# Attention stage of a fused graph network: the scores of two steps issued as one group, and logits made two steps ahead

### Which function is being tuned?

```python
q2 = (q @ wiq.T + biq).reshape(N, H, D).transpose(1, 0, 2)   # k2, v2 likewise
scores = jnp.einsum('hnd,hmd->hnm', q2, k2) * scale + mask[None]
attn = jax.nn.softmax(scores, axis=-1)
out = jnp.einsum('hnm,hmd->hnd', attn, v2)
out = out.transpose(1, 0, 2).reshape(N, OUT_F)
return out @ wo.T + bo
...
x = _layernorm(x + _L0(...)); x = _layernorm(x + _L1(...))
```

### What was edited?

At every even g the loop of TensorE now gives the scores of steps g+2 and g+3 one after the other, before the transposes; at odd g it gives none. They use the same four banks as before. VectorE makes the logits of step g+2 in iteration g, where it made those of g+1. Nothing else is edited.

```diff
@@ VectorE, main loop
-                if EARLY <= g + 1 < PAIRED:
-                    logits(g + 1)
+                if EARLY <= g + 2 < PAIRED:
+                    logits(g + 2)
                 if g - TURN < PAIRED:
                     take_pt_lo(g - TURN)
                 if EARLY <= g < PAIRED:
...
@@ TensorE, main loop
+                if g % 2 == 0 and EARLY <= g + 2 < PAIRED:
+                    scores(g + 2)
+                    scores(g + 3)
                 if g - TURN < PAIRED:
                     turn_p(g - TURN)
-                if EARLY <= g + 2 < PAIRED:
-                    scores(g + 2)
                 if 0 <= k < 4:
                     n_tile(k * UNIT, o_hi, o_lo, k * N, 1, k == 0, False)
                 if g >= WEIGH:
```

### Where does the old version spend its time?

How to read it: one execution, slowest core, us unless ns; L and a number is a source line. 1 busy time by engine, 2 the same in 40 slices (tenths; PEclk the granted TensorE clock), 3 DMA queues, 4 the chain that set the end, 5 groups by cost and what they waited for, 6 DMA issues and landing times.

```text
span 759.9 us, 10592 instructions
## 1 busy us (share of the span) xinstructions
PE 744.8 (98%) x3757; PEld 647.0 (85%) x3757; DVE 379.8 (50%) x800; ACT 296.1 (39%) x465; POOL 405.5 (53%) x267
## 2 busy tenths in 40 slices
PE   9999999999999999999999999999999999999994
PEld 6999999998777788787888888888888888888883
DVE  5699995446369937651232414232232414232975
ACT  6463434334459833642322322322322322324312
POOL 4147788874678843454445445445445445445941
PEclk9999999999999999999999999999999999999997
DMA  8975555456311256733332332332332332325302
GB/s 328 401 294 138 139 131 147 115 134 199 58 1 1 47 177 192 306 125 100 111 107 88 110 107 86 110 106 88 110 103 90 111 102 91 111 83 165 113 28 84
DMA packets 34327, 97.58 MB, mean 128 GB/s; under 512 B 12086, under 2 KB 12087, under 8 KB 33782
## 3 DMA queue, kind: packets, MB, share of 16 engines
q1 hardware_dynamic: 24336, 92.42, 35.4%
q0 software_dynamic: 9616, 4.61, 4.7%
q10 hardware_dynamic: 342, 0.13, 0.1%
HBM read 89.59 MB, written 7.55 MB: 128 GB/s over the span
## 4 chain that ended last, share of the span: by engine, by line
PE 66%; POOL 12%; DMA 11%; issue 6%; DVE 3%; ACT 1%; POOLq 0%; SPq 0%; ACTq 0%; DVEq 0%
PE bank L1200 18%; PE bank L1201 18%; PE bank L1202 18%; DMA count_table<-found,place_at 6%; POOL count_table L533 5%; PE bank L1473 5%; PE bank L1470 4%; POOL late_table L521 3%; POOL mask_table L509 3%; DMA raw<-weights 3%; DMA mask_table<-mask_value,place_at 2%; PE bank L1318 2%; PE bank L1304 1%; POOL w_lo L480 1%; PE bank L1437 1%
## 5 line engine op out<-in xcount | busy, mean ns | idle before, releaser
L480 POOL TENSOR_TENSOR w_lo<-raw,w_hi 128x1024 fp32r<-128x1024 f32 x86 | 213.7, 2488 | 215.1 <-ACT w_hi L627 182.2
L627 ACT ACTIVATE w_hi<-raw 128x1024 fp32r<-128x1024 f32 x104 | 110.0, 1058 | 205.0 <-PE bank L1202 196.3
L1202 PE MATMUL bank<-w_hi,mean_lo 128*128 128x512 f32 x378 | 148.4, 393 | 0.0
L1201 PE MATMUL bank<-w_lo,mean_hi 128*128 128x512 f32 x378 | 148.3, 392 | 0.0
L1200 PE MATMUL bank<-w_hi,mean_hi 128*128 128x512 f32 x378 | 147.1, 389 | 0.0
L1140 DVE TENSOR_TENSOR bank<-bank,rcount 128x384 f32<-128x384 f32 x64 | 36.3, 567 | 199.3 <-PE bank L1473 199.1
L533 POOL DMA_INDIRECT count_table<-found,place_at x51 | 85.9, 1684 | 46.5 <-DMA count_table<-found,place_at 38.5
L1202 PEld LDWEIGHTS bank<-w_hi,mean_lo 128*128 128x128 f32 x378 | 70.9, 188 | 14.9
L1200 PEld LDWEIGHTS bank<-w_hi,mean_hi 128*128 128x128 f32 x378 | 71.1, 188 | 13.4
L1201 PEld LDWEIGHTS bank<-w_lo,mean_hi 128*128 128x128 f32 x378 | 70.9, 188 | 13.6
L865 DVE TENSOR_TENSOR w_lo<-raw,w_hi 128x1024 fp32r<-128x1024 f32 x56 | 68.4, 1222 | 24.5 <-ACT w_hi L627 10.7
(11 more groups left out here) (215 smaller groups left out, 1400.6 us busy)
## 6 DMA issues: line engine op xcount, KB each, us to landing
raw<-weights SPq DMA_DIRECT2D x144, 512.0 KB, 3.4
count_table<-nothing SPq DMA_DIRECT2D x8, 576.0 KB, 10.4
a_hi<-count_table SPq DMA_DIRECT2D x1, 4608.0 KB, 14.7
keys_b<-key_row POOLq DMA_DIRECT2D x1, 1728.0 KB, 15.6
xt_raw<-x_t SPq DMA_DIRECT2D x4, 384.0 KB, 7.5
keys_a<-key_row POOLq DMA_DIRECT2D x1, 1536.0 KB, 8.6
x<-x_nat SPq DMA_DIRECT2D x1, 1536.0 KB, 6.5
out_dram<-result SPq DMA_DIRECT2D x6, 256.0 KB, 2.0
```

The source lines that it names most:

```text
L480: g.tensor_tensor(w_lo[:, s], raw[:, s], w_hi[:, s], ALU.subtract).then_inc(lo_split, 1)
L627: a.activation(w_hi[:, s], raw[:, s], ACT.Copy).then_inc(hi_split, 1)
L1201: mm(dst, l_hi, r_lo, start=False, stop=False)
L1202: return mm(dst, l_lo, r_hi, start=False, stop=stop)
```

### How fast was the old version?

| | |
|---|---|
| time, median of 3 runs | 760.39 us (760.3 to 760.7) |
| profiled execution | 761.67 us |
| its span | 759.9 us |
| TensorE matmul busy | 744.8 us, 98% |
| VectorE busy | 379.8 us, 50% |
| ScalarE busy | 296.1 us, 39% |
| GpSimd busy | 405.5 us, 53% |
| granted TensorE clock, mean | 0.995 of full |
| `scores` matmuls (L1304) | from 184.7 to 261.7 us, 24 steps |
| `turn_p` transposes (L1318) | from 214.5 to 283.3 us, 24 steps |

### What happened to the run time?

New time over old: 1.0036, so close to no change.

The change made the kernel slower: 763.32 us (763.07 to 764.54, 7 runs) against 760.79 us (760.3 to 761.78, 7 runs) of the kernel before beside it. The ratio is 1.0036, 95% interval 1.0026 to 1.0047. The profiled execution has a span of 761.8 us against 759.9 us, at the same granted clock (0.995).

The account below looks back on a forecast made before the run. TensorE, never resting in the attention loop, was taken as the bound: at most 3.8 us of shape changes saved, capped at about 1.8 us by VectorE and ScalarE, about 1.5 us kept. 760.4 - 1.5 = 758.9 us, range 757.3 to 760.9.

Parts of the forecast that it names:

- the logits two steps ahead: VectorE's logits in the attention loop: making them two steps ahead mostly keeps the second scores' banks free in time; no size given.
- A change of array shape: TensorE between transposes, scores and full-height work: weight loads idle 0.17 and 0.25 us; pairing saves about 0.42 us per two steps.
- what happens in the loop reaches the end: After the attention loop TensorE runs without waits, so the gain there, about 1.5 us, should reach the end.
- the ceiling: Attention loop: VectorE and ScalarE can follow a loop at most 5 to 6% shorter, about 1.8 us over roughly 33 us.
- fed unevenly: Transposes follow two score groups at even iterations, none at odd, feeding ScalarE and VectorE unevenly; some of the gain is lost.
- The slow way that was named: Even iterations' later transposes idle ScalarE 0.3 us more per two steps, loop 2.7 us longer, near 762.4 us; slower: chance 0.17.

### Why was the prediction wrong?

The forecast was 758.9 us, a small gain, in a range of 757.3 to 760.9 us; 763.32 us was measured.

**What the cause is.** The change gives the scores in pairs ahead of the transposes, and this takes TensorE work out of the stretches in which ScalarE and VectorE finish what TensorE needs next. From an even step's transposes to the odd step's it leaves 1.77 us where some 2.6 us were, and at every step the weighing follows the transposes at once, without the 0.72 us of scores between. Two duties of the side engines no longer fit: VectorE's 1.22 us weight splits, which stand in its list ahead of the logits and the low halves, and the emptying of the one weighing bank at each change of head pair (ScalarE 0.58 us, then VectorE 0.60 us, begun only when ScalarE is through with the exponentials and VectorE with its low halves). TensorE's weight loads waited 7.8 us for VectorE's products in the loop, where they waited 2.1 us (gaps at changes of array shape left out). Six steps of the changed loop took 17.41 us against 16.12 us before, 1.29 us more; with the splits cut to 32 columns in both kernels 16.34 against 15.68 us, 0.66 us more; with splits and emptying cut in both 15.30 against 15.66 us, 0.36 us less. Six steps taken four iterations later give 1.65 us more, 0.68 us more and 0.29 us less. That turn of sign, with the order of the work left as it is, shows the cause. These are distances in one trace of each kernel; the times of the runs scatter too much to show it. It isn't whole either: three saved pairs of shape changes are worth some 1.2 us in six steps, and 0.36 us came through, mostly because the emptied bank was still waited for (0.69 us). Whether the logits two steps ahead cost something of their own wasn't tried; with both duties cut they don't keep the changed kernel from being ahead. (Over the whole loop the change cost 2.24 us.)

**What was right.** A change of array shape was said to cost 0.17 + 0.25 = 0.42 us, so that a pair of scores saves that much in two steps. Undisturbed pairs of iterations in the changed kernel are 4.80 us apart (scores at 236.76 and 241.56 us), against 5.24 us before (242.68 and 247.92 us): 0.44 us. Other undisturbed pairs before lie at 5.17 to 5.26 us, so it is about 0.4 us. The Trainium skill says under "TensorEngine Tiling (Array Packing)", Key Properties, that changing the tiling mode drains TensorE; the idle 0.17 and 0.25 us at the two changes agree with it. It was also right that what happens in the loop reaches the end: 2.24 us there, and 1.9 us on the span.

**The step that failed** was the ceiling: since VectorE was busy for 7.6 and ScalarE for 7.5 of 8 us, they were taken to be able to follow a loop up to 5 or 6% shorter, and 1.5 us was left of the gain. A busy share says how much work fits on average. What bound the loop was how long each engine's list, in its order, had between two hand-overs. TensorE was full before because each of these chains ended in time or nearly so. In the changed kernel VectorE had 6.98 and 7.23 us of work in windows where it had 7.6 us before: it had room over the window and was still late at the hand-over, since behind a split it worked without a gap from 231.68 to 237.42 us. The prediction did say that ScalarE and VectorE would be fed unevenly, but gave this only the 0.3 us between its ceiling of 1.8 us and the 1.5 us that it kept. It cost the whole saving and 2.24 us on top.

**The logits two steps ahead** were said to keep the second scores' banks free, mostly. That held but for two waits of 0.96 us, at the second scores of iterations 14 and 20, each one iteration behind a split; with the splits cut no wait for logits was longer than the gap at a change of shape.

**The slow way that was named**, later transposes that idle ScalarE at even iterations, came near in time (762.4 us) and not in the mechanism. ScalarE does wait longer for transposes (9.7 us from 212 to 268 us, where it waited 6.7 us), but with VectorE's splits alone cut that falls to 7.7 us, so most of it follows from VectorE's list. TensorE's own long waits are at the odd step's transposes, at the weighing and at the second scores, all for VectorE. With one step's scores ahead of evenly spaced transposes the kernel took 763.22 us, and there it was above all the bank's emptying that held TensorE for longer than before (3.5 us of weight-load waits in five, where the kernel before had there the gap at a change of shape and nothing beyond it).

### What carries over to other kernels?

When work of the bottleneck engine is moved, list what other engines do behind it: each instruction that goes away from between two others also shortens the time in which a third engine must hand something back. Compare that distance, and not the busy share, with the length of the chain (here 1.77 us against a split, logits and a low half), and look at the iteration with the extra duty in it (a weight split, the emptying of a bank) and not at the mean one. A grouping of this kind should come together with a place for those duties where the distance is long.

### What did the runs show that was not expected?

The weighing bank's emptying, in all only 1.2 us at every third step, goes with a loss of 0.3 to 0.5 us per three steps as soon as the scores stand ahead of the transposes, even without pairs: three steps take about 8.5 us (2.57 + 2.57 + 3.34) in place of 7.96 to 8.16 us. This rests on the waits; the emptying was not cut in that order. And the kernel before wasn't quite at its end either: with the splits cut its six steps fall from 16.12 to 15.68 us, though TensorE's matmuls fill the whole of its windows. A full row of matmuls hid 0.44 us of waits there. And a wait has to be read by its length as well as by its label: gaps of 0.25 to 0.31 us that bear VectorE's name were no longer than those at a change of array shape with nothing waited for.
